# A fused post-norm decoder layer: where rows are normalised, how the context is projected, when operands are loaded, and the order of TensorE's work in self-attention

### What does this kernel compute?

```python
x = layernorm(x + self_attention(x))            # x: (4, 512, 1024), 32 query heads, 8 kv heads of 32, rotary, causal
x = layernorm(x + cross_attention(x, ctx))      # ctx: (4, 64, 1024), 32 query heads, 8 kv heads of 128
x = layernorm(x + ffn(x))
# cross_attention
q = query @ Wq + bq                             # (B, 512, 32 heads x 128)
k, v = split(ctx @ Wkv + bkv, 2)                # (B, 64, 8 x 128) each: the context product
o = softmax(q k^T / sqrt(128)) v
return o @ Wo + bo
# ffn
base = x @ W_base.T + b_base
gate = softmax(x @ W_gate.T) ; thr = sigmoid(x @ W_thr.T + b_thr) / 8
w = max(gate - thr, 0), divided by its sum (1 where that is 0)
return base + 2 * sum_e w_e * (x @ A_e.T) @ B_e.T
# layernorm(x) = (x - mean) / sqrt(var + 1e-5), over the 1024 columns, all in float32
```

### Which lines change?

- In self-attention TensorE turns the first part of the next head's probabilities before the first scores, not after them, and VectorE takes the reciprocal of the row sums for the head three ahead, not two, and later in its list.
- The context product is made of three fp32r products for each float32 one. Its weights and the context are loaded during the output projection, into space of `attended` and `wo_raw` that is no longer read; ScalarE and VectorE split them inside the stage. The product with the query bias stands after 12 of 16 heads, not at the end.
- The eight row tiles of the first half are loaded into `acc` during the context stage, as are the first query weights; cross-attention turns them from there and then overwrites them with the sums' start.
- Cross-attention no longer measures or normalises its rows. The first half is stored to `x2` as it is, pair of tiles by pair of tiles, while the second half is being turned; the second half stays in `acc`. The first two tiles are measured and scaled during the last pair of heads.
- The feed-forward stage measures, scales and shifts the tile two ahead (VectorE, ScalarE, VectorE, GpSimd); tiles 8 to 15 are copied from `acc`.
- Half of the subtractions for the feed-forward weights move from GpSimd to VectorE.

The diff, cut to its core:

```diff
             def step(n, lap, parity):
                 for j in range(GQ):
                     ahead = lambda u: score(n + 1, 1 - parity, lap + parity, j, u)
+                    turn_p(n + (j + 1) // GQ, (j + 1) % GQ, 0)
                     ahead(0)
-                    for part in range(2):
-                        turn_p(n + (j + 1) // GQ, (j + 1) % GQ, part)
+                    turn_p(n + (j + 1) // GQ, (j + 1) % GQ, 1)
                     ahead(1)
...
                     find_lowest(n + 1, j, 0)
-                    invert(n + (j + 2) // GQ, (j + 2) % GQ)
                     split_lo(n + (j + 1) // GQ, (j + 1) % GQ, 0)
                     find_lowest(n + 1, j, 1)
                     split_lo(n + (j + 1) // GQ, (j + 1) % GQ, 1)
+                    invert(n + (j + 3) // GQ, (j + 3) % GQ)
...
+def make_raw_rows(nc, c, ctx):
+
+    sb = lambda n, s: ctx.enter_context(nc.sbuf_tensor(n, s, F32))
+    rows = {"x": sb("rows", [P, 2, D]), "stats": sb("rows_stats", [P, 2, D // BANK, 6]), "agg": sb("rows_agg", [P, 2, 2])}
+    rows.update({n: sb("rows_" + n, [P, 2]) for n in ("std", "rstd", "offset", "cell", "carrier")})
+    rows.update({n: [c.semaphore(f"rows_{n}{s}") for s in range(2)] for n in ("loaded", "measured", "rooted", "inverted", "normed")})
+    return rows
+
+
+def measure_rows(dve, rows, i, s):
+
+    dve.wait_ge(rows["loaded"][s], 16 * i + 16)
+    layer_stats(dve, rows["x"][:, s], rows["stats"][:, s], rows["agg"][:, s], rows["cell"][:, s:s + 1], rows["measured"][s], 2 * i)
+
+
+def root_rows(act, rows, eps, i, s):
+
+    act.wait_ge(rows["measured"][s], 2 * i + 2)
+    act.bass.scalar.activation(rows["std"][:, s:s + 1], rows["agg"][:, s, 1:2], ACT.Sqrt, bias=eps[:]).then_inc(rows["rooted"][s], 1)
+
+
+def invert_rows(dve, rows, i, s):
+
+    nc = dve.bass
+    rstd, offset = rows["rstd"][:, s:s + 1], rows["offset"][:, s:s + 1]
+    dve.wait_ge(rows["rooted"][s], i + 1)
+    nc.vector.reciprocal(rstd, rows["std"][:, s:s + 1]).then_inc(rows["inverted"][s], 1)
+    dve.wait_ge(rows["inverted"][s], 2 * i + 1)
+    nc.vector.scalar_tensor_tensor(out=offset, in0=rows["agg"][:, s, 0:1], scalar=-1.0, in1=rstd, op0=ALU.mult, op1=ALU.mult).then_inc(rows["inverted"][s], 1)
+
+
+def normalise_rows(pool, rows, i, s):
+
+    pool.wait_ge(rows["inverted"][s], 2 * i + 2)
+    x, carrier = rows["x"][:, s], rows["carrier"][:, s:s + 1]
+    pool.bass.gpsimd.tensor_tensor(carrier, rows["rstd"][:, s:s + 1], rows["rstd"][:, s:s + 1], ALU.mult)
+    pool.bass.gpsimd.tensor_scalar(x, x, rows["rstd"][:, s:s + 1], rows["offset"][:, s:s + 1], ALU.mult, ALU.add).then_inc(rows["normed"][s], 1)
...
+            chunks = list(zip(wkv_raw, range(NCH)))
+            sp.dma_start(ctx_raw, ctxT.rearrange("(k p) n -> p k n", p=P)).then_inc(wkv_loaded, 16)
+            load_wkv(chunks[NCH - 2:])
+            for b in range(1, B):
+                load(b, 0)
+                load(b, 1)
+                sp.wait_ge(o_split[1], 2 * b)
+                load_wkv(chunks[2 * b - 2:2 * b])
+                load(b, 2)
+                load(b, 3)
+            sp.wait_ge(wkv_loaded, 16 * (NCH + 1))
...
+        w = [sb(f"wkv{n}", [P, WS, KD, CW], F32R) for n in ("h", "l")]
+        ct = [sb(f"ctxT{n}", [P, KD, NB], F32R) for n in ("h", "l")]
...
+            sp.dma_start(bias[:], bkvT).then_inc(b_loaded, 16)
+            sp.dma_start(bq[:], bqT).then_inc(b_loaded, 16)
+            sp.dma_start(wq_raw[:], wqT[0:2 * XD, :].rearrange("(h p) n -> p h n", p=P)).then_inc(wq_loaded, 16)
+            sp.wait_ge(w_split, split_count(NCH // 2 - 1))
+            for j in range(HT // 2):
+                sp.dma_start(acc[:, 2 * j:2 * j + 2], x1[2 * j * P:(2 * j + 2) * P, :].rearrange("(t p) n -> p t n", p=P)).then_inc(x_first[j], 16)
...
+                    for n, (hw, hc) in enumerate(SPLIT3):
+                        last = nc.tensor.matmul(ps[:, h % 2, 0:NB], w[hw][:, i % WS, k, h % CH * XD:(h % CH + 1) * XD], ct[hc][:, k, :],
+                                                start=(k == 0 and n == 0), stop=(k == KD - 1 and n == 2))
                 last.then_inc(summed, 1)
+
+            for h in range(XKV + XKV // 2):
+                project(h)
...
+            for h in range(XKV + XKV // 2, 2 * XKV):
+                project(h)
...
+            def store(j):
+                for i in range(OJ):
+                    sp.wait_ge(added[i], HT * (XPAIRS - 1) + 2 * j + 2 + CR)
+                at = j * 2 * P
+                sp.dma_start(x2[at:at + 2 * P, :].rearrange("(t p) n -> p t n", p=P), acc[:, 2 * j:2 * j + 2]).then_inc(stored[j], 16)
...
                 if hf:
-                    load_wq(XPAIRS * hf + 1, 1)
-                    load_wo(XPAIRS * hf + 1, 1)
-                    store(hf - 1)
+                    load_wq(XPAIRS, 0)
+                    for t in range(HT):
+                        for i in range(2):
+                            if t >= 2:
+                                sp.wait_ge(x_turned[i], HT + t - 1)
+                        at = HL + t * P
+                        sp.dma_start(x_st[:, t % 2], x1[at:at + P, :]).then_inc(x_staged[t % 2], 16)
+                        if t == 1:
+                            load_wo(XPAIRS, 0)
+                        elif t % 2:
+                            store(t // 2 - 1)
+                    store(HT // 2 - 1)
+                    load_wq(XPAIRS + 1, 1)
+                    load_wo(XPAIRS + 1, 1)
+                else:
+                    load_wo(0, 0)
                 for t in range(0, HT, 2):
                     if hf:
-                        sp.wait_ge(stored[t // 2], 16 * hf)
+                        sp.wait_ge(stored[t // 2], 16)
+                    else:
+                        for i in range(2):
+                            sp.wait_ge(x_turned[i], t + 2)
                     at = hf * HL + t * P
...
+            for s in range(2):
+                sp.dma_start(raw_rows["x"][:, s], x2[s * P:(s + 1) * P, :]).then_inc(raw_rows["loaded"][s], 16)
...
+                if hf:
+                    pe.wait_ge(x_staged[t % 2], 16 * (t // 2) + 16)
+                    rows = x_st[:, t % 2]
+                else:
+                    pe.wait_ge(x_first[t // 2], 16)
+                    rows = acc[:, t]
...
+                    if last and hf:
+                        for s in range(2):
+                            root_rows(act, raw_rows, c.eps, 0, s)
...
+                        if last and hf:
+                            measure_rows(dve, raw_rows, 0, b)
...
                         split_x(hf + 1, t)
-                    else:
-                        measure(hf, t)
-            invert_root(HALVES - 1)
+            for k in range(W6_POOL, KD):
+                dve.wait_ge(wf_hi, k + 1)
+                nc.vector.tensor_tensor(w6[1][:, k, :], w6_raw[:, k, :], w6[0][:, k, :], ALU.subtract).then_inc(w6_ready, 1)
...
+            for s in range(2):
+                normalise_rows(pool, raw_rows, 0, s)
+            for k in range(W6_POOL):
...
+            for n in range(2, NT):
+                i, s = divmod(n, 2)
+                sp.wait_ge(x_based[s], i + CR)
+                sp.wait_ge(x_turned[s], 2 * i + CR)
+                sp.dma_start(x_in[:, s], x2[n * P:(n + 1) * P, :] if n < HT else acc[:, n - HT]).then_inc(raw_rows["loaded"][s], 16)
...
                     split_h(*after(i, s, -1))
-                if not last:
+                if left == 2:
+                    measure_rows(dve, raw_rows, *after(i, s, 2))
+                if left:
                     split_x(*after(i, s, 1), 1)
+                if left == 2:
+                    invert_rows(dve, raw_rows, *after(i, s, 2))
                 if not first(i, s):
                     finish(*after(i, s, -1))
```

More of the change, by code:

```diff
@@ L44 @@
 HT = NT // HALVES
+NCH = 8
+CW = 2 * XKV * XD // NCH
 NE, R = 8, 16
@@ L692, in load, with load_wkv @@
                 sp.dma_start(x_in[:, s], x[bass.ds(b * L + tt * P, P), :]).then_inc(x_loaded[s], 16)
+            def load_wkv(of):
+                for raw, i in of:
+                    sp.dma_start(raw, wkv[:, i * CW:(i + 1) * CW].rearrange("(k p) n -> p k n", p=P)).then_inc(wkv_loaded, 16)
             load(0, 0)
@@ L786, in _, with project_context @@
                     nc.vector.tensor_scalar(z[:, s], y[:, s], agg[:, s, 0:1], rstd[:, s], ALU.subtract, ALU.mult).then_inc(finished[s], 1)
-def project_context(nc, c, ctxT, wkv, bkvT, bqT, kvT, qbias):
-    CH, WS = 2, 4
-    NCH = 2 * XKV // CH
+def project_context(nc, c, ctx_raw, wkv_raw, k_twice, bkvT, bqT, kvT, qbias, x1, acc, x_first, wqT, wq_raw, wq_loaded):
+    CH, WS, K2 = 2, 3, 2
+    PIECES = KD // K2
     NB = B * XL
@@ L821, in _, with project @@
+            sp.dma_start(wq_raw[:], wqT[0:2 * XD, :].rearrange("(h p) n -> p h n", p=P)).then_inc(wq_loaded, 16)
+            sp.wait_ge(w_split, split_count(NCH // 2 - 1))
+            for j in range(HT // 2):
```

(114 more changed lines are left out.)

77 lines of the change are left out of this document (13 added, 64 removed).

### What did one profiled run look like?

The page is one execution under the profiler, slowest core; times in us unless marked ns, Lnnn a source line. Parts: engine busy times, 40 slices in busy tenths (PEclk is TensorE's granted clock), DMA queues, the critical chain, the costliest instruction groups (busy, mean ns, idle before and its releaser), DMA issues. The chain is left out here.

```text
span 2426.8 us, 39421 instructions
## 1 busy us (share of the span) xinstructions
PE 2273.7 (94%) x12370; PEld 1917.6 (79%) x12370; DVE 1642.6 (68%) x2929; ACT 1082.4 (45%) x2422; POOL 984.3 (41%) x1093
## 2 busy tenths in 40 slices
PE   8999799999999799688999999988999999949997
PEld 7888677777777688577888888877888888739997
DVE  4765488888888644206777777796777777734554
ACT  3221399999999400015344344443433443422332
POOL 3563277777777766102222222214222222241110
PEclk9999899999999899889999999999999999979999
DMA  5443344444444233534211212235111212231111
GB/s 180 152 137 98 108 120 134 99 103 99 99 99 101 78 147 147 175 112 166 69 69 69 69 69 69 86 105 191 69 69 69 69 69 69 89 129 52 69 69 52
DMA packets 135191, 244.24 MB, mean 101 GB/s; under 512 B 50304, under 2 KB 59520, under 8 KB 135136
## 3 DMA queue, kind: packets, MB, share of 16 engines
q1 hardware_dynamic: 128224, 218.36, 28.9%
q10 hardware_dynamic: 6912, 25.17, 2.6%
HBM read 170.07 MB, written 56.62 MB: 93 GB/s over the span
## 5 line engine op out<-in xcount | busy, mean ns | idle before, releaser
L1203 DVE TENSOR_TENSOR acc<-o_ps,acc 128x512 f32<-128x512 f32 x512 | 342.4, 687 | 111.3 <-PE o_ps L1035 94.6
L629 POOL TENSOR_TENSOR probs<-probs,share 128x128 f32<-128x128 f32 (+3 forms) x520 | 358.0, 720 | 126.5 <-DVE share L598 126.5
L1299 POOL TENSOR_TENSOR xp<-xp,xshare 128x512 f32<-128x512 f32 x64 | 66.8, 1044 | 638.9 <-DVE xshare L1192 638.9
L1102 ACT CAST uh<-gu_ps 64x512 fp32r<-64x512 f32 x256 | 148.9, 582 | 308.9 <-PE gu_ps L995 305.7
L548 ACT ACTIVATE probs<-sc,low 128x128 f32<-128x128 f32 (+3 forms) x524 | 276.6, 545 | 0.0
L602 DVE TENSOR_TENSOR pTl<-tp,pTh 128x512 fp32r<-128x512 f32 (+1 forms) x258 | 212.8, 825 | 63.8 <-ACT pTh L553 49.8
L1178 DVE TENSOR_TENSOR ul<-gu_ps,uh 64x512 fp32r<-64x512 f32 x256 | 176.2, 688 | 79.1 <-ACT uh L1102 77.3
L1035 PE MATMUL o_ps<-uh,xpTh 128*128 128x512 f32 x512 | 208.4, 407 | 12.8 <-DVE acc L1203 12.8
L1005 PE MATMUL s_ps<-x1Th,gh 128*128 128x512 f32 x512 | 208.1, 406 | 1.5 <-DVE x1Tl L1209 1.5
L1288 POOL TENSOR_TENSOR xwol<-xwo_raw,xwoh 128x512 fp32r<-128x512 f32 x128 | 161.6, 1294 | 117.4 <-ACT xwoh L1096 117.4
L1005 PE MATMUL s_ps<-x1Th,gl 128*128 128x512 f32 x512 | 202.4, 395 | 0.0
(11 more groups left out here) (193 smaller groups left out, 5380.0 us busy)
## 6 DMA issues: line engine op xcount, KB each, us to landing
wq_raw<-in_wqT_dram SPq DMA_DIRECT2D x32, 1024.0 KB, 4.8
xwo_raw<-in_xa_wo_dram SPq DMA_DIRECT2D x32, 1024.0 KB, 4.9
qT<-qs SPq DMA_DIRECT2D x396, 64.0 KB, 1.8
x_raw<-in_xT_dram SPq DMA_DIRECT2D x32, 256.0 KB, 3.6
qs<-qk_hi SPq DMA_DIRECT2D x32, 256.0 KB, 2.0
qs<-qk_lo SPq DMA_DIRECT2D x32, 256.0 KB, 2.0
rest<-both SPq DMA_DIRECT2D x64, 128.0 KB, 2.2
attended<-both SPq DMA_DIRECT2D x64, 128.0 KB, 2.3
```

Source lines behind the costliest of these rows:

```text
L629: nc.gpsimd.tensor_tensor(s, s, share[:, j, q:q + 1].to_broadcast([P, PW[q]]), ALU.mult).then_inc(shared, 1)
L1203: nc.vector.tensor_tensor(a, o_ps[j][:], a, ALU.add).then_inc(added[j], 1)
```

### What were the times without the change?

| | us |
|---|---|
| median of 3 runs | 2430.47 (2429.93 to 2431.4) |
| the profiled execution, its own time | 2428.48 |
| its span in the trace | 2426.8 |
| TensorE matmul busy | 2273.7 (94%) |
| VectorE busy | 1642.6 (68%) |
| ScalarE busy | 1082.4 (45%) |
| GpSimd busy | 984.3 (41%) |

### What was expected?

The prediction took TensorE to set the time nearly everywhere. Minus 28 us in self-attention, 25 in the context stage, 5 at the change of halves and 20 at the feed-forward step sum to minus 78 us: 2352 us, between 2330 and 2385.

### Faster or slower?

The kernel now needs 4.1% less time.

The changed kernel takes 2329.4 us (median of 4 runs, 2328.64 to 2330.84) against 2430.34 us (4 runs, 2429.93 to 2431.4) in the same measurement: a ratio of 0.9585, 95% interval 0.9568 to 0.9601, about 101 us faster. The span of the profiled execution went from 2426.8 to 2329.1 us, 97.7 us less. The forecast was 2352 us, between 2330 and 2385.

The account below looks back on a forecast made before the run.

Parts of the forecast that it names:

- four places named: Self-attention, context stage, change of halves, step to the feed-forward stage: minus 28, 25, 5 and 20 us, where TensorE idles or multiplies float32.
- The term that missed: Self-attention: turning before the scores removes ScalarE's idle time, 42 us in the stage; minus 28 us after other waits.
- the one for the context product: Context stage: 384 fp32r matmuls of 256 columns take 46 us instead of 58.
- the one for the change of halves: Cross-attention, between halves: TensorE's 4.9 us wait for the sums goes, extra traffic may cost a little; minus 5 us.
- the discount: Self-attention: other waits take back part of ScalarE's 42 us of idle time, leaving minus 28 us.
- a loop through ScalarE and TensorE: Self-attention, each head: the turn stood behind scores waiting for ScalarE's last exponent; ScalarE idled 33.8 us in 103 of 128 heads.
- the earlier reciprocal keeps GpSimd ahead: Self-attention: moving the reciprocal earlier keeps GpSimd ahead; no size of its own within the minus 28 us.
- The forecast's worst case: Self-attention: scores come late for VectorE, 0.7 us more in each of 128 heads, 2470 us; chance of slower 0.03.
- Context stage, forecast -25: Context stage: product 46 us instead of 58, wait about 6 us shorter, rows already loaded save 7; minus 25 us.
- rows already loaded: Context stage, before the first cross-attention scores: having the rows loaded saves another 7 us.
- a little for traffic: Change of halves: extra traffic beside the row loads may cost a little, within the minus 5 us.
- Step to the feed-forward stage, forecast -20: Border before feed-forward: without subtracting, scaling, storing and loading back, the first product starts about 20 us earlier; minus 20 us.

### Why was the prediction right about the places and wrong about sizes?

Forecast were 2352 us, 78 us less than before, at least 2330; measured were 2329.4 us, and the traces differ by 97.7 us. All four places named gave a gain. The term that missed is self-attention, 19.6 us too small; the one for the context product was 7.7 us too large, and the one for the change of halves came out near its forecast by luck. The main cause of the measured outcome is the new order in self-attention, 47.6 of the 97.7 us in the traces. Shown by undoing its two edits alone: the kernel then took 2377.92 us and the stage was 506.8 us long again.

- **Self-attention, forecast -28, measured -47.6 us.** The step that failed is the discount, "other waits will take some back". The prediction had extrapolated ScalarE's idle time to 42 us in the stage and then took off a third for waits that might come instead. None came on ScalarE. Its idle time before the cast of the turned probabilities fell from 44.3 to 2.2 us, 42.1 us less, and its busy time in the stage fell from 462.17 to 456.61 us, as its records overlap more (a cast lasts 754 ns in the mean, not 693). The two make 47.7 us. There was a number against the discount: ScalarE's own work in the stage came to 462 us of 506. TensorE showed 493.2 us busy, which looked like a second limit; but its records overlap, and with the same matmuls (3,327 and 3,328 records) it showed 454.51 us afterwards. A copy of 0.19 us added to each head of the new order cost 0.17 us a head (2351.43 us), and ScalarE was busy for 350.00 of 350 us there: ScalarE is the limit now.
- **Why the order mattered, and what the reciprocal does.** Forecast was that the turn, standing behind the scores, closes a loop through ScalarE and TensorE, and that the earlier reciprocal keeps GpSimd ahead. Both halves hold, and the whole gain needs both. With the turn alone moved ahead the kernel took 2494.14 us: reciprocal, GpSimd, turn and scores wait for each other in a ring of 4.86 us a head against 3.58. With the reciprocal alone moved it took 2360.16 us, and the stage 490.2 us: 16.6 of the 48.2 us between 506.8 and 458.6. So the loop was not in each head and not through ScalarE and TensorE alone, as forecast: the reciprocal was more than help for GpSimd, whose result reached the turn in the old order without slack. When the same copy was added to the old order (2415.79 us, 38 us more), the turn waited for GpSimd for 40.5 us instead of 9.4. The forecast's worst case, 0.7 us more a head, came true in form for the turn moved alone (0.90 us a head more than in the old order), and was kept off by the moved reciprocal.
- **Context stage, forecast -25, measured -20.5 us.** The wait before the product shrank by 6.6 us (forecast 6), and what lies between its end and the first scores by 9.6 us (forecast 7 for rows already loaded). The product was forecast 12 us shorter, and product and bias product together are 4.3 us shorter. The matmuls start 0.12 us apart, as estimated. What was missed is TensorE's clock (granted clock 1.00 is 2.4 GHz, 0.50 is 1.2 GHz): the bias product of 64 matmuls with 4 columns now stands in the midst, the granted clock falls to 0.50 about 3 us into it, and the context matmuls behind it run 0.21 us apart until 1013 us. Bias product 10.8 us instead of 8.6, and 14.3 us for the last 96 matmuls instead of 11.5: 5 us given back. Another 2.7 us is the half clock at the start of the stage, until about 965 us: the first 288 matmuls took 37.3 us, not 34.6. The kernel before had that start too, inside its 58.30 us (granted clock 0.50 from 1013 to 1018 us); the forecast set it against matmuls that all ran at full clock. The three make 7.7 us, the difference between 12 and 4.3. They are worked out from distances between starts; no run moved the bias product back. But in the traces of all eight kernels the clock fell inside the bias product, 2.6 to 5.6 us after its start. With the reciprocal alone moved it fell 4.8 us in, and context matmuls and bias product took 59.6 us, not 62.4: the amount given back depends on when it falls. In the kernel before it fell 5.6 us in, with nothing but the rest of the bias product behind it.
- **Change of halves, forecast -5, measured -6.1 us (+4.1 and -10.2).** The forecast took away TensorE's wait for the sums and a little for traffic; that the total fits is luck. In the first 70 us or so of the second half TensorE's waits fell from 13.2 to 4.4 us: the one for the sums (4.5 us) went, but so did most of one for ScalarE (4.28 us, now 0.78) and one for GpSimd (1.9 us). With the two long waits went two stretches of half clock that began in them (granted clock 0.50 from 1637 to 1643 us and from 1657 to 1663 us, matmuls of 512 columns 0.43 us apart instead of 0.23): some 5 us by an estimate, half of the 5.6 and 4.6 us that TensorE worked at that clock. The forecast had no term for that clock. Against it, turning the second half's rows takes 1.7 us more (24.9 us against 23.2, with 259 GB/s moved against 136), as was held possible, though no run isolates the stores; and the pairs of heads of the first half take some 0.15 us more each, 2.4 us in all, with the same waits. The pairs of the second half grow by as much. The score matmuls of 512 columns start 234 ns apart in the median, not 232; why, stays open.
- **Step to the feed-forward stage, forecast -20, measured -22.8 us.** With all subtractions on GpSimd again TensorE's wait at this border was 11.0 us instead of 6.2 and the span 5.7 us longer, so some 5 us come from dividing the subtractions with VectorE. The larger share, 17 or 18 us, is left for the rows being normalised inside the pipeline; it is had by subtraction, and fits the 23.3 us that TensorE waited for the rows before. That this costs nothing there holds: the feed-forward stage is 1.1 us shorter, with VectorE and GpSimd doing the norm beside TensorE.

### What carries over to other kernels?

Before discounting a wait that goes, add up the work of the engine that waits and of the others, by the distances between starts: in self-attention that left the gap free, and it came back in full. When an instruction is moved ahead on one engine, look at what its input hangs on in the lists of the others; moved alone, the turn made the kernel 2.6% slower than it was, with its partner edit it is the largest gain. A layer norm at a border costs its chain of measuring, scaling, storing and loading; two tiles ahead in a pipeline that TensorE bounds it cost nothing here. A wait of 4 us can cost more than 4 us: look at the granted clock behind it.

### What did the runs show of the hardware?

- TensorE, never idle, lost its clock in a row of 64 float32 matmuls of 4 columns: granted clock 1.00 at 996.5 to 999 us, 0.50 from 1000 to 1012 us, 1.00 again from 1013 us, 5.7 us after wide matmuls had come back. The clock fell inside this product in the traces of all eight kernels. In the kernel before, where the product stood at the end, only its own last 3 us ran at half clock; putting it back there was not tried.
- In two waits of TensorE of 4.28 and 4.46 us at the start of the second half the clock of the kernel before fell to 0.50, and came back some 6 and 5 us after work had come back.
- VectorE's subtraction of two SBUF operands took 1.37 us when it started 0.06 us after an addition of GpSimd, and 0.29 us with no GpSimd instruction beside it. With the turn alone moved ahead the same instruction had a median of 1.16 us.
- A plain float32 product of 256 columns shows as two matmul records, 0.228 us each in the mean (256 records in 58.30 us for 128 products, part of them at half clock); the three fp32r matmuls in its place take 0.36 us together at full clock.
